# One level of Strassen's scheme in the first product of a mixture-of-experts block

**Trace summary.** The page is one execution under the profiler, slowest core; times in us unless marked ns, Lnnn a source line. Parts: engine busy times, 40 slices in busy tenths (PEclk is TensorE's granted clock), DMA queues, the critical chain, the costliest instruction groups (busy, mean ns, idle before and its releaser), DMA issues.

```text
span 1949.6 us, 28971 instructions
## 1 busy us (share of the span) xinstructions
PE 1776.7 (91%) x10281; PEld 870.4 (45%) x10282; DVE 1103.0 (57%) x2063; ACT 717.9 (37%) x1136; POOL 438.7 (23%) x391
## 2 busy tenths in 40 slices
PE   7678888887449999999999999999999999999997
PEld 4244444443224444444444444444444444444443
DVE  4687777744657546545654654565465456545222
ACT  2276666665214143134214313421431342143121
POOL 2166666663110102021110202111020211102011
PEclk8679999998569999999999999999999999999998
DMA  4334344334434625453462545356244535622011
GB/s 157 83 92 120 121 120 121 99 131 149 134 118 147 162 87 136 122 138 94 140 162 87 133 123 137 94 142 162 86 131 120 137 97 144 162 86 55 6 22 22
DMA packets 160859, 223.20 MB, mean 114 GB/s; under 512 B 18602, under 2 KB 96810, under 8 KB 160734
## 3 DMA queue, kind: packets, MB, share of 16 engines
q1 hardware_dynamic: 146398, 187.82, 31.6%
q0 software_dynamic: 14336, 33.56, 8.7%
HBM read 174.00 MB, written 33.55 MB: 106 GB/s over the span
## 4 chain that ended last, share of the span: by engine, by line
PE 70%; issue 3%; POOL 1%; ACT 0%; DMA 0%; DVE 0%; POOLq 0%; DVEq 0%
PE p_hidden L1867 11%; PE p_hidden L1869 11%; PE p_hidden L1868 11%; PE p_results L1880 11%; PE p_results L1882 11%; PE p_results L1881 11%; PE p_tokens_T L1855 1%; PE p_counts L1855 0%; PE p_counts L1835 0%; POOL out_rows L1387 0%; DMA results<-normed_rows,index_gather 0%; POOL parts L1410 0%; ACT results L1454 0%; PE p_counts L1798 0%; PE p_counts L1805 0%
## 5 line engine op out<-in xcount | busy, mean ns | idle before, releaser
L1442 ACT ACTIVATE hidden<-p_hidden,b_scaled,relu_scale 128x512 f32<-128x512 f32 x256 | 198.8, 777 | 906.2 <-PE p_hidden L1869 906.2
L1697 DVE CAST hidden_hi<-hidden 128x512 f16<-128x512 f32 x256 | 110.0, 430 | 633.8 <-ACT hidden L1442 633.6
L1867 PE MATMUL p_hidden<-tokens_hi,weights_hi 128*128 128x512 f16 x1024 | 388.7, 380 | 1.6 <-DVE tokens_lo L1709 1.5
L1868 PE MATMUL p_hidden<-tokens_lo,weights_hi 128*128 128x512 f16 x1024 | 388.6, 379 | 0.0
L1869 PE MATMUL p_hidden<-tokens_hi,weights_lo 128*128 128x512 f16 x1024 | 388.6, 379 | 0.0
L1880 PE MATMUL p_results<-weights_hi,hidden_hi 128*128 128x512 f16 x1024 | 388.1, 379 | 0.0
L1882 PE MATMUL p_results<-weights_hi,hidden_lo 128*128 128x512 f16 x1024 | 388.1, 379 | 0.0
L1881 PE MATMUL p_results<-weights_lo,hidden_hi 128*128 128x512 f16 x1024 | 388.1, 379 | 0.0
L1387 POOL DMA_INDIRECT out_rows<-results,index_scatter x64 | 109.7, 1714 | 824.4 <-ACT results L1454 809.8
L461 POOL TENSOR_TENSOR probs<-exps,probs 128x512 f16<-128x512 f32 x160 | 188.9, 1185 | 139.6 <-ACT probs L504 137.9
L1699 DVE TENSOR_TENSOR hidden_lo<-hidden,hidden_hi 128x512 f16<-128x512 f32 x256 | 177.4, 693 | 8.8
(11 more groups left out here) (292 smaller groups left out, 2092.4 us busy)
## 6 DMA issues: line engine op xcount, KB each, us to landing
weights_raw<-in_w SPq DMA_DIRECT2D x256, 256.0 KB, 4.0
weights_scanned<-in_w SPq DMA_DIRECT2D x118, 512.0 KB, 3.6
x_in<-in_x SPq DMA_DIRECT2D x8, 1024.0 KB, 5.4
x_rows<-in_x SPq DMA_DIRECT2D x8, 1024.0 KB, 6.1
q_stack<-q_hi SPq DMA_DIRECT2D x64, 128.0 KB, 3.4
out_rows<-x_rows SPq DMA_DIRECT2D x8, 1024.0 KB, 4.3
normed_rows<-x_normed SPq DMA_DIRECT2D x8, 1024.0 KB, 4.5
q_stack<-q_lo SPq DMA_DIRECT2D x32, 128.0 KB, 3.3
```

The costliest lines, as they stand in the source:

```text
L1442: act.activation(hf[:, s % 2, :], p1[:, s % 2, :], ACT.Relu, scale=relu_scale[:, bass.ds(e, 1)], bias=b1s[:, bass.ds(e * FC + s % FC, 1)]) ...
L1867: pe.matmul(p1[:, s % 2, :], wh[:, c, cols], xh[:, tb, k, :], start=k == 0, stop=False)
L1868: pe.matmul(p1[:, s % 2, :], wh[:, c, cols], xl[:, tb, k, :], start=False, stop=False)
```

**Timings so far.**

| | before |
|---|---|
| median of 3 | 1953.5 us (1952.15 to 1954.93) |
| profiled execution | 1951.63 us, span 1949.6 us |
| PE busy | 1776.7 us (91%) |
| DVE busy | 1103.0 us (57%) |
| ACT busy | 717.9 us (37%) |
| POOL busy | 438.7 us (23%) |
| DMA | 223.20 MB, mean 114 GB/s |

**Reference program.**

```python
logits = xf @ router_w + router_b
scores = softmax(logits)
G, idx = top_k(scores.T, K)                       # E=8 experts, K=1024 tokens each
toks = xf[idx]                                    # h=512
h1 = relu(einsum('ekh,ehf->ekf', toks, w1) + b1)  # f=2048
eo = einsum('ekf,efh->ekh', h1, w2) + b2
y = zeros_like(xf).at[idx].add(eo * G)
x = x + tanh(g_ffn[0]) * y
```

**Modification.** The hidden units are taken in pairs of chunks and the tokens in two halves, which makes the first product of a pair a 2x2 block product; it is computed with seven block products in place of eight (Winograd's form), each three f16 matmuls for each of two k-slices: 42 matmuls for a pair and all tokens, where there were 48. GpSimd adds and subtracts blocks of weights and tokens ahead of it, and VectorE adds up the products from three PSUM banks into the hidden values. ReLU now runs from SBUF to SBUF, and the low half of the hidden values is made by GpSimd. The experts' scan for weight maxima moves from VectorE to ScalarE. An expert has 16 steps: in the first seven TensorE mixes the seven products of the next pair with the eight groups (`g0` to `g7`) of the second product, in the next eight there are only groups, and the last holds the first pair of the next expert. Compaction of the next expert's lists stands at the head of the steps 2 and 3, its scale at the head of step 7. All eight token tiles of an expert are gathered and transposed before its first product, in steps 3 to 6 of the expert before.

```diff
-RING = 8
+RING = 4
...
-STEPS = BLOCKS * FC
+PAIRS = FC // 2
+STEPS = BLOCKS * PAIRS
...
+        pa = ps("p_products", [P, 3, 512])
...
+        PRODUCTS = ("11*11", "S2*T2", "S1*T1", "12*21", "S3*T3", "S4*22", "22*T4")
+        UP_BLOCKS = {"11*11": (0, 0, 0), "S2*T2": (4, 3, 1), "S1*T1": (3, 2, 2), "12*21": (1, 1, 0), "S3*T3": (5, 4, 1),
+                     "S4*22": (6, 5, 2), "22*T4": (2, 6, 1)}
+        SUMS_OF_PAIR = 7
+        MIXED = (0, 1, 2, "g0", "g1", 3, "g2", 4, "g3", "g4", 5, "g5", 6, "g6", "g7")
+        SCANS_AT = (1, 3, 3, 3, 3, 3)
+        TILES_AT = {4: (0, 1, 2), 5: (3, 4, 5), 6: (6, 7)}
...
+        TOKENS_AT = {7: (0, 1), 8: (2,), 9: (3,), 10: (4,), 11: (5,), 12: (6,)}
+        TOKEN_SUMS_AT = {7: (0, 1), 8: (2,), 9: (3,)}
+        SCALE_AT = (6, 7, 8)
...
+        def unit_at(e, s, last):
+
+            if s < PAIRS - 1:
+                return (e, s + 1)
+            return (e + 1, 0) if s == STEPS - 1 and not last else None
...
+            def weight_sums(e, j):
...
+                pool.tensor_tensor(wsum[:, 0], a21, a22, ALU.add).then_inc(w_parts, 1)
+                pool.tensor_tensor(wsum[:, 2], a11, a21, ALU.subtract).then_inc(w_parts, 1)
+                pool.wait_ge(w_parts, number * 3 + 2)
+                pool.tensor_tensor(wsum[:, 1], wsum[:, 0], a11, ALU.subtract).then_inc(w_parts, 1)
+                pool.wait_ge(w_parts, number * 3 + 3)
+                pool.tensor_tensor(wsum[:, 3], a12, wsum[:, 1], ALU.subtract).then_inc(w_sums, 1)
...
+            def hidden_low(e, j, k):
+
+                high, low, _ = hidden_halves(j, k)
+                pool.wait_ge(hid_hi, pair_number(e, j) * 4 + k + 1)
+                pool.tensor_tensor(low, hid[:, k, :], high, ALU.subtract).then_inc(hid_lo, 1)
...
+                    if unit:
+                        product_out(*unit)
+                        for owner, n, part in downs:
+                            weights_high(owner, n, part)
+                        if s == 0 and not is_zero(e):
+                            scale(e - 1, 1)
+                        for k in range(4):
+                            for owner, n, part in islice(ups, 1):
+                                weights_high(owner, n, part)
+                            for n in islice(scans, 1):
+                                scan_next(e + 1, n)
+                            relu(*unit, k)
+                            for q in islice(tiles, 1):
+                                tokens_out(e + 1, q)
+                    else:
...
+            def product_sum(e, j, k):
+
+                number = pair_number(e, j)
+                products, sums, low = number * len(PRODUCTS), number * SUMS_OF_PAIR, number * 4
+                if k == 0:
+                    dve.wait_ge(first_out, number + 1)
+                    past(dve, sums_done, sums)
+                    dve.wait_ge(up_done, products + 2)
+                    done = dve.tensor_tensor(both[:, :], pa[:, 1], first[:, :], ALU.add)
+                elif k == 1:
+                    dve.wait_ge(sums_done, sums + 1)
+                    dve.wait_ge(up_done, products + 3)
+                    done = dve.tensor_tensor(three[:, :], pa[:, 2], both[:, :], ALU.add)
+                elif k == 2:
+                    past(dve, hid_lo, low - 3)
+                    dve.wait_ge(up_done, products + 4)
+                    done = dve.tensor_tensor(hid[:, 0, :], pa[:, 0], first[:, :], ALU.add)
+                elif k == 3:
+                    dve.wait_ge(sums_done, sums + 2)
+                    past(dve, hid_lo, low - 2)
+                    dve.wait_ge(up_done, products + 5)
+                    done = dve.tensor_tensor(hid[:, 1, :], pa[:, 1], three[:, :], ALU.add)
+                elif k == 4:
+                    done = dve.tensor_tensor(both[:, :], pa[:, 1], both[:, :], ALU.add)
+                elif k == 5:
+                    past(dve, hid_lo, low - 1)
+                    dve.wait_ge(up_done, products + 6)
+                    done = dve.tensor_tensor(hid[:, 2, :], pa[:, 2], three[:, :], ALU.add)
+                else:
+                    dve.wait_ge(sums_done, sums + 5)
+                    past(dve, hid_lo, low)
+                    dve.wait_ge(up_done, products + 7)
+                    done = dve.tensor_tensor(hid[:, 3, :], pa[:, 1], both[:, :], ALU.add)
+                done.then_inc(sums_done, 1)
...
+            def hidden_high(e, j, k):
+
+                dve.wait_ge(relu_done, pair_number(e, j) * 4 + k + 1)
+                if k == 0:
+                    if j > 1:
+                        dve.wait_ge(down_done, e * STEPS + j - 1)
+                    elif not is_zero(e):
+                        dve.wait_ge(down_done, e * STEPS + j + 1 - PAIRS)
+                dve.tensor_copy(hidden_halves(j, k)[0], hid[:, k, :]).then_inc(hid_hi, 1)
...
+            def unit_work(e, j, others):
+
+                product_sum(e, j, 0)
+                product_sum(e, j, 1)
+                others(1)
+                product_sum(e, j, 2)
+                product_sum(e, j, 3)
+                product_sum(e, j, 4)
+                hidden_high(e, j, 0)
+                others(1)
+                product_sum(e, j, 5)
+                hidden_high(e, j, 1)
+                hidden_high(e, j, 2)
+                product_sum(e, j, 6)
+                others(2)
+                hidden_high(e, j, 3)
...
+                    if unit:
+                        unit_work(*unit, weights_of)
+                    weights_of(4)
+                    if s == 1 and not last:
                         carry(e + 1)
-                    if s == HALF_AT[0] - 2 and not last:
                         one_hot(e + 1, 0)
-                    if s == HALF_AT[1] - 2 and not last:
+                    if s == 2 and not last:
                         one_hot(e + 1, 1)
-                    if s == HALF_AT[1] - 1:
-                        hold(e)
-                    if s == HALF_AT[1] and not last:
-                        lists(e + 1)
-                    if s < 2 * SCANS and not last:
-                        scan_weights(e + 1, s)
...
+            def product(e, j, k):
+
+                number = pair_number(e, j)
+                weights, tokens, bank = UP_BLOCKS[PRODUCTS[k]]
+                if k == 0:
+                    pe.wait_ge(w_lo, e * LOADS + place_of(e, "up", j) + 1 + RING)
+                    past(pe, sums_done, (number - 1) * SUMS_OF_PAIR + 3)
+                if j == 0:
+                    pe.wait_ge(x_lo, e * BLOCKS7 + tokens + 1)
+                if k == 1:
+                    past(pe, sums_done, number * SUMS_OF_PAIR)
+                if k == 3:
+                    pe.wait_ge(first_out, number + 1)
+                if k > 3:
+                    pe.wait_ge(sums_done, number * SUMS_OF_PAIR + (1, 2, 5)[k - 4])
...
+                for z in range(2):
+                    begin, end = z == 0, z == 1
+                    pe.matmul(pa[:, bank], w1h[:, j % 2, weights, z, :], xh[:, tokens, z, :],
+                              start=begin, stop=False)
+                    pe.matmul(pa[:, bank], w1h[:, j % 2, weights, z, :], xl[:, tokens, z, :], start=False, stop=False)
+                    done = pe.matmul(pa[:, bank], w1l[:, j % 2, weights, z, :], xh[:, tokens, z, :], start=False, stop=end)
                 done.then_inc(up_done, 1)
...
+            def group(e, s, g):
+
+                tb, j = divmod(s, PAIRS)
+                chunk, t = divmod(g, TT)
+                high, low, at = hidden_halves(j, ((0, 3), (2, 1))[tb][chunk])
...
+                if t == 0:
+                    pe.wait_ge(hid_lo, pair_number(e, j) * 4 + ((1, 4), (3, 3))[tb][chunk])
+                if j == 0 and chunk == 0:
+                    pe.wait_ge(y_free, tile_count(e, tb, t) + 1)
+                tok, begin, end = slice(t * P, (t + 1) * P), j == 0 and chunk == 0, j == PAIRS - 1 and chunk == 1
+                pe.matmul(py[:, t, :], high[:, tok], w2h[:, at, :], start=begin, stop=False)
+                pe.matmul(py[:, t, :], high[:, tok], w2l[:, at, :], start=False, stop=False)
+                done = pe.matmul(py[:, t, :], low[:, tok], w2h[:, at, :], start=False, stop=end)
+                if g == 2 * TT - 1:
+                    done.then_inc(down_done, 1)
...
             def expert(e, last):
                 for s in range(STEPS):
-                    if s < STEPS - 1:
-                        up(e, s + 1)
-                    elif not last:
-                        up(e + 1, 0)
+                    unit = unit_at(e, s, last)
+                    tiles = iter(TILES_AT.get(s, ()) if not last else ())
+                    if s in (2, 3) and not last:
+                        compaction(e + 1, s - 2)
                     if s == SCALE_AT[1] and not last:
                         scale_T(e + 1)
-                    if s == SCALE_AT[2] and not last:
-                        scale_all(e + 1)
-                    for tb, tiles in TILE_AT.items():
```

(194 more changed lines are left out.)

354 lines of the change are left out of this document (218 added, 136 removed).

**Effect.** The edit cost 10.5% of the run time.

The changed kernel takes 2156.7 us (median of four, 2156.5 to 2161.8): 1.105 times the time before, with a 95% interval of 1.104 to 1.107. That is 203 us slower, where 24 us had been forecast, and far above the range.

The account below looks back on a forecast made before the run. The prediction took TensorE to bound the experts' part. From 1953.5 us it took off 84 for matmuls, added 105 for seven transitions and 4 for expert 0: 1978 us, between 1925 and 2018.

Parts of the forecast that it names:

- The direction and its reason: Whole kernel: slower, chance 0.65, since 84 us leave TensorE but seven transitions between experts add 105 us.
- 15 us for a transition from one expert to the next: TensorE between experts: one-hot waits, smaller waits and lower clock cost 15 us, seven times, 105 us.
- Waits for the one-hot matrices: Compaction heading steps 2 and 3: TensorE waits 5 and 3.7 us; signals and smaller operations add some 2 us.
- the low half of the weight sums: VectorE after a step's last product: twice 0.746 us, within 6.4 us of work up to the one-hot matrix.
- Scale, fresh tiles and result banks: Each transition: the scale's transposes, freshly gathered tiles and the result banks at step 8 cost 3 us.
- The lower clock: Each transition: TensorE, idle for most of 5 us, gets a lower granted clock, costing 1 us.
- Durations taken from the kernel before: VectorE's operations priced by earlier rows: cast 0.43 us, carried lists 1.49 us, one-hot matrix 2.28 us.
- Expert 0 was forecast 4 us later: Before expert 0's first mixed step: all token tiles, sums and seven products are needed, 4 us more.
- The way to the other side: Transitions: shortest one-hot building and signals, smaller waits hidden, only 8 us each, giving 1930 us; chance of faster 0.30.

**Why the prediction was wrong.**

**The direction and its reason held.** The forecast was a slower kernel: 84 us saved on TensorE, and more than that lost in waits of TensorE for VectorE between experts. The saving is there (a step with seven products runs in 14.2 us where TensorE never waits) and the waits are there. The main cause of the outcome is these waits: 222 us of TensorE's idle time in the experts' part, none of it there before, with some 50 us of lower clock behind them. TensorE waits there because what heads its next step stands late in VectorE's program for the step before. That this order of the engines' programs makes most of the waits is shown: with one-hot matrices made a step earlier, groups of the second product put first, and the first half's results taken out of PSUM before two token splits, the kernel takes 2001.9 us, 155 us less than the changed kernel's 2156.7 us, which was 203 us slower than the kernel before, and no work is left out.

**The term that failed: 15 us for a transition from one expert to the next.** The prediction added up, for each of seven transitions, waits of TensorE for one-hot matrices, some smaller waits and a lower clock. Measured, an expert takes 198 us for 171, with about 10 us saved, so 37 us of cost:

- Waits for the one-hot matrices, forecast 5 + 3.7 + 2 = 10.7 us: measured 7.57 + 4.28 = 11.85 us. This part was right in sum.
- Waits at the head of a step for the weights of the next pair of hidden chunks, not forecast: 8.4 us at four heads (2.4, 1.8, 2.2 and 1.9 us), and hidden behind the one-hots at two more. Over all experts they are 71.8 us in 34 waits; with the one-hot matrices made a step earlier they came out in full, 104.6 us in 48. The prediction counted the low half of the weight sums as a link in front of the one-hots, and did not ask who waits for it next: the first product of the following step does, at every head. This is the step that failed.
- Scale, fresh tiles and result banks, forecast 3 us: measured 1.7 us for the scale, none for the tiles, 5.8 and 1.7 us for the result banks in steps 8 and 0. The large one comes from VectorE's operations of 2.1 and 2.2 us on a handful of numbers and two token splits of 4.9 us together, beside GpSimd's sums. With the results alone taken out ahead of these splits the kernel took 2111.3 us, 45 us less.
- The lower clock, forecast 1 us: about 6 us. It is paid after each of the four waits of 2.4 us and more, not once.

**Durations taken from the kernel before were too short.** The sum priced VectorE's operations by rows in which GpSimd was mostly idle (busy for 22 of 177 us; now for 101 of 198). A cast of 0.43 us took 0.51, the carried lists 2.2 for 1.5. With 15 of 16 parts of GpSimd's new subtraction left out, the kernel with the three better orders took 1956.4 in place of 2001.9 us, so GpSimd's new work is the second cause, 45 us and some 6 more for two fills that only that run has. Longer operations of VectorE are not all of it: 12.5 us were waits of TensorE for the subtraction itself.

**Expert 0 was forecast 4 us later.** Its first group starts at 597.7 us, before at 577.0; with 36 more matmuls done by then (8 us) that is 13 us late. The last expert, which prepares no next one, was counted without waits; it waited for the weights of a pair six times, 12 us in sum.

**The way to the other side** was a transition of only 8 us, and 1930 us. No run reached it: even the three orders with most of GpSimd's subtraction left out end at 1956 us, of which the two fills are some 6 us.

What stays open: the 12 us or so between the waits and clock counted and the whole; what GpSimd's sums of weights and tokens cost by themselves; the chain that kept the groups put first alone from gaining (2154.9 us, 2 us less), from GpSimd's scatters of the last results through the weight sums to ScalarE, which was read from a trace and not taken away by itself; and whether a better placing would bring the kernel below its time before. No order tried here did.

**What to carry to other kernels.**

When work leaves the bounding engine, list for every item at the head of its steps what the item waits for, where that stands in the producer's program, and what the bounding engine still has to do at that moment; a buffer filled late in step s and used first in step s + 1 can be a wait at every step, as the weights of the next pair were here. Price the producer's operations with the neighbours they will have, not with those they had. Moving the one-hot matrices and the taking out of results in the producer's program, and three groups ahead in the consumer's, left no work out here and was worth 155 us of 203; but an order that pays only after another wait is gone (groups first: 2 us alone, about 40 us with the others) is easily thrown away.

**What the runs showed of the hardware.**

Several operations of VectorE with all their operands in SBUF took longer when a tensor operation of GpSimd was already running. The split of a token block took 1.22 us alone and 2.48 us beside GpSimd's (medians; the longest 3.23 us), a cast 0.42 and 0.89 us (medians, without overlap and with GpSimd at work for over 60% of it), an operation on three numbers 0.155 us before and 2.2 us now. The last one ended together with the token sum that had started 0.15 us ahead of it (start, us):

```profile
1129.67 2.20 DVE L1764 TENSOR_SCALAR powers<-max_all 1x3 int32<-1x3 int32 x1
...
1129.52 2.34 POOL L1527 TENSOR_TENSOR gathered<-tokens_T,gathered 128x1024 f32<-128x1024 f32 x1
```

Where VectorE's operation came first, GpSimd's was the longer one: the second one-hot matrix kept its 2.28 us, and the subtraction that began 0.16 us behind it took 3.13 us, which takes 1.16 us alone.

```profile
1053.17 2.28 DVE L1896 TENSOR_TENSOR onehot_p<-iota_p,pos_mod 128x2048 bf16<-128x2048 bf16 x1
...
1053.33 3.13 POOL L1540 TENSOR_TENSOR hidden_lo<-hidden,hidden_hi 128x512 f16<-128x512 f32 x1 [1.50 <-DVE hidden_hi L1962]
```

Sums that read one operand from PSUM took 0.68 to 0.69 us in either case. The Trainium skill, in "SBUF — State Buffer", section "Who interferes with whom", says that VectorE shares a pair of ports with GpSimd, that its instructions in a two-port mode and those with two inputs in SBUF contend for it, and that in the first case whoever issues first has it for the whole instruction while the other blocks. The trace agrees: the three-number operation took 2.2 us beside a token sum of 2.34 us and ended with it.

TensorE's clock was lower behind most of the longer waits. In the experts' part of the changed kernel, behind 29 of the 30 waits of 2.4 us and more, six to thirteen matmuls, mostly seven or eight, started 0.43 us apart, which is the 1.2 GHz level, before 0.22 us came back; behind 37 of the 38 waits of 1.6 to 2.2 us none did. The two exceptions, none behind a wait of 2.7 us and eight behind one of 2.2 us, show that the length of the wait alone does not decide. The Trainium skill, in "TensorE: Matmul & The Clock Gate", section "What's actually happening", calls the lower level the default that activity lifts; the 0.43 us behind nearly all of the long waits agrees with that.
